# Reordering the side work of a selective-scan layer

**Trace summary.** How to read it: one execution, slowest core, us unless ns; L and a number is a source line. 1 busy time by engine, 2 the same in 40 slices (tenths; PEclk the granted TensorE clock), 3 DMA queues, 4 the chain that set the end, 5 groups by cost and what they waited for, 6 DMA issues and landing times. The chain is left out here.

```text
span 4444.9 us, 52813 instructions
## 1 busy us (share of the span) xinstructions
PE 3716.9 (84%) x12614; PEld 1305.1 (29%) x12710; DVE 3507.9 (79%) x5399; ACT 2335.5 (53%) x3576; POOL 2102.2 (47%) x1358
## 2 busy tenths in 40 slices
PE   3877877877878788787877589999999969999999
PEld 1222222222222222222222223333333324444444
DVE  2888888988889888888885278888888857766776
ACT  2665565656665565555663146666666633333332
POOL 2777777777777777777775112222222220000000
PEclk7888888888888888888887679999999979999999
DMA  3111111111111111111111111111111100000000
GB/s 114 56 45 58 62 49 42 58 58 56 42 46 58 63 45 43 59 60 54 41 50 48 72 59 49 39 58 58 54 44 48 58 29 3 8 5 5 5 7 8
DMA packets 104363, 201.81 MB, mean 45 GB/s; under 512 B 7406, under 2 KB 30846, under 8 KB 103710
## 3 DMA queue, kind: packets, MB, share of 16 engines
q1 hardware_dynamic: 104094, 199.47, 12.9%
HBM read 161.22 MB, written 37.29 MB: 45 GB/s over the span
## 5 line engine op out<-in xcount | busy, mean ns | idle before, releaser
L1009 POOL TENSOR_TENSOR state<-state,c_rep 128x1024 f32<-128x1024 f32 x512 | 1220.2, 2389 | 462.1 <-DVE state L854 434.4
L854 DVE TENSOR_TENSOR_SCAN state<-decay,p_drive 128x1024 f32<-128x1024 f32 x512 | 1170.8, 2287 | 57.2 <-DVE p_drive L846 13.7
L687 ACT ACTIVATE decay<-dt_rep,a_neg 128x511 f32<-128x511 f32 x1030 | 671.0, 710 | 347.1 <-DVE state L854 309.4
L1692 DVE TENSOR_REDUCE row_max<-p_scores 128x1 f32<-128x512 f32 x1088 | 683.2, 679 | 138.9 <-PE p_scores L1438 136.9
L1586 ACT ACTIVATE probs_T<-p_scores_T 128x512 f32<-128x512 f32 x1024 | 562.2, 598 | 322.7 <-PE p_scores_T L1456 318.0
L450 PE MATMUL p_y<-state,w 128*32 128x512 f32 x2064 | 636.3, 700 | 84.6 <-DVE p_drive L846 72.5
L846 DVE TENSOR_TENSOR p_drive<-dtu_rep,p_b 128x1024 f32<-128x1024 f32 x512 | 627.3, 1225 | 93.8 <-DMA dtu_rep<-dt_scratch 28.9
L1438 PE MATMUL p_scores<-k_stack,q_stack 72*128 72x512 bf16 x1088 | 441.2, 417 | 35.0 <-DMA q_stack<-q_k_scratch 19.6
L1456 PE MATMUL p_scores_T<-q_stack,k_stack 75*128 75x512 bf16 x1024 | 403.5, 404 | 50.2 <-DMA q_stack<-minus_max_parts 37.9
L439 PE MATMUL p_b<-b_parts,pick_b 128*128 128x512 bf16 x418 | 184.9, 443 | 272.7 <-DVE p_drive L846 260.0
L2165 ACT ACTIVATE gated<-p_gate 128x512 f32<-128x512 f32 x272 | 162.4, 597 | 408.2 <-PE p_gate L2077 403.3
(11 more groups left out here) (231 smaller groups left out, 4815.5 us busy)
## 6 DMA issues: line engine op xcount, KB each, us to landing
c_rep<-c_scratch SPq DMA_DIRECT2D x136, 256.0 KB
dt_rep<-dt_scratch SPq DMA_DIRECT2D x132, 256.0 KB
dtu_rep<-dt_scratch SPq DMA_DIRECT2D x132, 256.0 KB
k_stack<-q_k_scratch SPq DMA_DIRECT2D x216, 96.0 KB
q_stack<-q_k_scratch SPq DMA_DIRECT2D x216, 96.0 KB
dt_scratch<-dt_dtu SPq DMA_DIRECT2D x34, 512.0 KB, 5.4
q_k_scratch<-q_k_parts SPq DMA_DIRECT2D x36, 384.0 KB, 2.8
w<-w_in SPq DMA_DIRECT2D x1, 4456.0 KB, 14.1
```

The source lines that it names most:

```text
L687: nc.scalar.activation(dA[:, i % RA, 1:], dt_rep[:, k % 2, i % 2, 1:], ACT.Exp, scale=a_neg[:, i:i + 1]).then_inc(decayed.sem, 1)
L854: nc.vector.tensor_tensor_scan(flat(pair(hs, j)), flat(pair(dA, j)), flat(p_dr[:, :, :]), 0.0, ALU.mult, ALU.add).then_inc(scanned.sem, 1)
L1009: nc.gpsimd.tensor_tensor(pair(hs, j), pair(hs, j), crep[:, j % NG0, :].unsqueeze(1).broadcast_to([P, 2, T]), ALU.mult)\
L1692: nc.vector.tensor_reduce(mx[:, j, h:h + 1], p_s[i % 3][:, :], AX.X, ALU.max).then_inc(maxed.sem, 1)
```

**Starting point.**

| what | before |
|---|---|
| median of 3 runs | 4457.94 us |
| profiled execution, its time and its span | 4446.67 us, 4444.9 us |
| TensorE, VectorE busy | 84%, 79% of the span |
| ScalarE, GpSimd busy | 53%, 47% of the span |
| drive product on VectorE (L846) | 512 of 1225 ns each |
| scan on VectorE (L854) | 512 of 2287 ns each |

**Reference program.**

```python
# selective scan: 256 channels (d), 32 states (n)
xn = _rmsnorm(x, norm_w)
u, z = jnp.split(jnp.einsum('bld,ed->ble', xn, in_proj_w), 2, axis=-1)
u = jax.nn.silu(_causal_depthwise_conv(u, conv_w, conv_b))
dt, Bm, Cm = jnp.split(jnp.einsum('bld,ed->ble', u, x_proj_w), [DT_RANK, DT_RANK + D_STATE], axis=-1)
dt = jax.nn.softplus(jnp.einsum('blr,dr->bld', dt, dt_proj_w) + dt_proj_b)
# for each position t:  h = exp(dt*A)*h + dt*B*u ;  y = sum_n h*C
y = _selective_scan(u, dt, A, Bm, Cm, D_param)
out = x + jnp.einsum('ble,de->bld', y * jax.nn.silu(z), out_proj_w)
...
# FFN, 128 -> 512 -> 512 -> 512 -> 128; _tlin is a product and a scale for each output
h = jax.nn.silu(_tlin(x, w1_w, w1_s)) * _tlin(x, w2_w, w2_s)
h = jax.nn.gelu(_tlin(h, h1_w, h1_s), approximate=False)
h = jax.nn.gelu(_tlin(h, h2_w, h2_s), approximate=False)
return _tlin(h, w3_w, w3_s)
```

**Change tried.** Only the half-steps at which side work stands in the four streams change. In `feed` the FFN's input statistics go from half-step 18 to 21, its first products from 24 to 30 to 28 to 34, its gates from 34, 36, 38, 40 to 41, 44, 47, 50, the first hidden products from 41 to 54 to 51 to 61. In `feed_end` the second hidden products go from 0 to 13 to 4 to 14, the last product from 17 to 18. In `prepare` x, dt, B, C and softplus move two half-steps back. No operation is added, removed or resized.

```diff
@@ -531,12 +531,12 @@
                 project_u(s, 0, at - 15)
             if at in (20, 21, 22, 23):
                 project_u(s, 1, at - 20)
-            if at == 25:
+            if at == 27:
                 project_x(s, b)
-            if at in (27, 29):
-                project_dt(s, (at - 27) // 2)
-            if at in (32, 33):
-                project_bc(s, b, at - 32)
+            if at in (29, 31):
+                project_dt(s, (at - 29) // 2)
+            if at in (34, 35):
+                project_bc(s, b, at - 34)
             if at in (42, 44):
                 project_z(s, (at - 42) // 2)
 
@@ -547,24 +547,24 @@
                 project_out(s, b, at - 12, last_step)
 
         def feed(s, at):
-            if at == 22:
+            if at == 25:
                 f_turn(s)
-            if at in (24, 26, 28, 30):
-                f_first(s, (at - 24) // 2)
-            if at in (33, 35, 37, 39):
-                f_second(s, (at - 33) // 2)
-            if at in (41, 42, 45, 46, 49, 50, 53, 54):
-                m, k = divmod((41, 42, 45, 46, 49, 50, 53, 54).index(at), 2)
+            if at in (28, 30, 32, 34):
+                f_first(s, (at - 28) // 2)
+            if at in (39, 42, 45, 48):
+                f_second(s, (at - 39) // 3)
+            if at in (51, 52, 54, 55, 57, 58, 60, 61):
+                m, k = divmod(at - 51, 3)
                 f_hidden1(s, m, 2 * k)
                 f_hidden1(s, m, 2 * k + 1)
 
         def feed_end(s, at):
-            if at in (0, 1, 4, 5, 8, 9, 12, 13):
-                m, k = divmod((0, 1, 4, 5, 8, 9, 12, 13).index(at), 2)
+            if at in (4, 5, 7, 8, 10, 11, 13, 14):
+                m, k = divmod(at - 4, 3)
                 f_hidden2(s, m, 2 * k)
                 f_hidden2(s, m, 2 * k + 1)
-            if at in (17, 18):
-                f_third(s, at - 17)
+            if at in (18, 19):
+                f_third(s, at - 18)
 
         for at in range(NT):
             prepare(0, 0, at)
@@ -719,36 +719,36 @@
                 read_uz(s, b, (19, 24).index(at))
             if at == 24:
                 silu_u(s, b)
-            if at == 26:
+            if at == 28:
                 read_x(s)
-            if at in (28, 30):
-                read_dtp(s, b, (at - 28) // 2)
-            if at == 30:
+            if at in (30, 32):
+                read_dtp(s, b, (at - 30) // 2)
+            if at == 32:
                 softplus_exp(s, b)
                 softplus_ln(s, b)
-            if at == 34:
+            if at == 36:
                 read_bc(s, b)
             if at in (43, 45):
                 read_uz(s, b, NH + (at - 43) // 2)
 
         def feed(s, at):
-            if at == 20:
+            if at == 23:
                 f_normalize(s)
-            if at == 23:
+            if at == 26:
                 f_copy(s)
-            if at in (25, 27, 29, 31):
-                f_read(f1_ready, f1_read, "w1_s", g2_gelu, s - 1, s, (at - 25) // 2)
-            if at == 31:
+            if at in (29, 31, 33, 35):
+                f_read(f1_ready, f1_read, "w1_s", g2_gelu, s - 1, s, (at - 29) // 2)
+            if at == 35:
                 f_activate(s, f1_read, f_silu, fr, ACT.Silu)
-            if at in (43, 47, 51, 55):
-                f_read(g1_ready, g1_read, "h1_s", f_gated, s, s, (at - 43) // 4)
-            if at == 55:
+            if at in (53, 56, 59, 62):
+                f_read(g1_ready, g1_read, "h1_s", f_gated, s, s, (at - 53) // 3)
+            if at == 62:
                 f_activate(s, g1_read, g1_gelu, fg, ACT.Gelu)
 
         def feed_end(s, at):
-            if at in (2, 6, 10, 14):
-                f_read(g2_ready, g2_read, "h2_s", g1_gelu, s, s, (at - 2) // 4)
-            if at == 14:
+            if at in (6, 9, 12, 15):
+                f_read(g2_ready, g2_read, "h2_s", g1_gelu, s, s, (at - 6) // 3)
+            if at == 15:
                 f_activate(s, g2_read, g2_gelu, fg, ACT.Gelu)
 
         for at in range(NT):
@@ -881,17 +881,17 @@
         def prepare(s, b, at):
             if at == 0:
                 a_stat(s)
-            if at == 37:
+            if at == 39:
                 softplus_mask(s, b)
 
         def feed(s, at):
-            if at == 18:
+            if at == 21:
                 f_stat(s)
-            if at in (34, 36, 38, 40):
-                f_gate(s, (at - 34) // 2)
+            if at in (41, 44, 47, 50):
+                f_gate(s, (at - 41) // 3)
 
         def feed_end(s, at):
-            if at == 20:
+            if at == 24:
                 f_out_stats(s)
 
         def mix_end(s, b, at):
@@ -1048,25 +1048,25 @@
         def prepare(s, b, at):
             if at == 0:
                 a_scales(s, b)
-            if at == 31:
+            if at == 33:
                 softplus_kept(s)
-            if at == 33:
+            if at == 35:
                 softplus_sub(s)
-            if at == 34:
+            if at == 36:
                 softplus_add(s)
-            if at == 36:
+            if at == 38:
                 split_b(s, b)
-            if at == 38:
+            if at == 40:
                 dt_sum(s, b)
-            if at == 39:
+            if at == 41:
                 dt_times_u(s, b)
 
         def feed(s, at):
-            if at == 18:
+            if at == 21:
                 f_scales(s)
 
         def feed_end(s, at):
-            if at == 21:
+            if at == 25:
                 f_add(s)
 
         def mix_end(s, b, at):
```

**After the run.** Run time went down by 2.4%.

| what | after |
|---|---|
| median of 4 runs | 4348.06 us (4345.89 to 4354.97) |
| kernel before, median of its 4 runs beside them | 4454.17 us |
| ratio of the times, 95% interval | 0.9762 (0.9735 to 0.9789) |
| profiled execution, its time and its span | 4354.97 us, 4353.2 us |
| VectorE, TensorE busy | 80%, 85% of the span |

A forecast was written before the change was run, and what follows sets the result against it. VectorE was taken to set the pace, about 3.7 us per pair of half-steps; of about 9.0 us of waits a block some 8 us should go in 16 blocks, about 125 us, giving 4335 us, between 4300 and 4395 us.

The forecast's parts named there:

- Both waits that it named: On VectorE, 4.75 us for the FFN's first gate and 4.26 us for its input statistics, about 9.0 us a block.
- the 125 us that it expected to go: Whole kernel: some 8 us of VectorE's waiting should go from each of 16 blocks, about 125 us.
- The statistics: VectorE's wait for GpSimd's residual sum: one more pair, 3.7 us, in front of the statistics, about 0.3 us should remain.
- The gate: VectorE's wait for ScalarE's silu: gate moves back seven half-steps, silu four; 0 to 1 us of waiting expected.
- ScalarE's extra table load: Between softplus and silu: one more decay with a table load, some 2.6 us; the 3.2 us mask stays ahead of the gate.
- TensorE has nearly two pairs of lead, so the six pairs should pass without a stop: First hidden products in six pairs in place of eight, 1.98 us a half-step at the fast clock: no stop.
- The slower way: TensorE's clock falls in the packed stretch, b products come late, time ends near 4620 us; slower given 0.05.
- up to 19 us: Lateness of the b products per block if TensorE's clock falls, products taking 2.08 us for two instructions in place of four.

**Why the prediction was right.**

**The sum.** The time came out at 4348 us, forecast was 4335 us in a range of 4300 to 4395 us. Both waits that it named did go: VectorE's wait for the FFN's first gate, and that for the statistics of the FFN's input. A block (one sequence, 64 half-steps in 32 pairs) has this account, from the waits and rows between 600 and 2200 us: the gate's wait from 4.75 to 0.09 us, the statistics' wait from 4.26 to 0.58 us, the softplus mask, an operation of VectorE, from 3.20 to 2.52 us, and against that the wait for the second half of y (the scan's output, which TensorE sums) from 0.55 to 2.93 us. That is 4.66 + 3.68 + 0.68 - 2.38 = 6.64 us, times 16 blocks 106 us; measured are 106 us (4454.17 to 4348.06). From the first to the last drive product the two profiles differ by 108.1 us, which the account explains. That it meets the measured 106 us to the microsecond is chance: the two profiled executions differ by 91.7 us only, since the changed one took 17.9 us longer behind the layer (2081.3 against 2063.4 us), for which no run gives a cause; in the eight kernels profiled this part took 2063 to 2092 us. Luck is also in how near the forecast came: the 125 us that it expected to go became 133 us of waits gone and 11 us from the mask, which it didn't foresee, less 38 us for y, which it didn't foresee either.

**The statistics.** The step was that three half-steps put one more pair of 3.7 us ahead of them and leave a rest of 0.3 us. The rest is 0.58 us. With the statistics alone put back the kernel took 4402.5 us and VectorE waited 4.27 us a block ahead of them again. This term was right in cause and size.

**The gate.** The step was that the gate moves back by seven half-steps and the silu, ScalarE's operation that it waits for, by four, so that the gate no longer waits. The size was right, the cause was not: with the gates put back to three half-steps behind the silu, as close as in the kernel before, the kernel took 4343.6 us and waited 0.2 us for the silu in 12 blocks. What went is the lateness of the silu itself. Before, ScalarE's stream had the second read of dt, the exponential, a table load and the logarithm directly ahead of it, and it ended 12.9 us after the scan of the pair that it belongs to (1039.68 against 1026.83); now it ends 6.5 us after (998.55 against 992.02). Moving x, dt, B, C and softplus alone, out of its way, took the wait for the silu away, but the second gate then waited 3.0 us a block for TensorE, which waited for dt, and the kernel took 4429.5 us. Moving the FFN alone, again with the gates three half-steps behind the silu, took 4348.1 us, with 0.74 us a block left of the wait. So the FFN's move carries the gain. The move of x, dt and softplus on top of it, with the gates as near, made the layer 14.3 us shorter in the profiles (2163.4 against 2177.7 us) and the time the same within its interval. ScalarE's extra table load, 1.28 us a block, which the forecast named, is there and delays nothing on VectorE.

**TensorE.** The step "TensorE has nearly two pairs of lead, so the six pairs should pass without a stop" was right as far as it goes: the packed first hidden products ran at the full clock but for their first half-step in 5 of 16 blocks, and VectorE never waited for B. But it looked at the spreading of B alone, which has that lead. The last sum over states of a block has none: it stands in TensorE's stream behind two half-steps of second hidden products, and VectorE asks for it at half-step 7. This is the term that was left out, 2.4 us a block or 38 us, and it is a matter of the clock. With no FFN products left in half-steps 0 and 1, TensorE waits for VectorE there, and the next stretch begins at a lower clock (0.69 granted in the stretch where before it was 1.00). In one block the same rows took 7.15 us in place of 5.14, and the wait grew by just these 2.0 us; in the block ahead of it they took 7.97 us, 2.83 us more, and the wait grew by 2.82 us. Before, a slow stretch (0.50) lay earlier, where VectorE didn't wait for it, and the products of half-steps 0 and 1 ended it. With useless products put into the empty half-steps the kernel did more work and took 4324.1 us; in a block with the stretch at the full clock the wait was 0.56 us, in one with the stretch at 0.74 it was 2.14 us, with the same work in the same order. With the second hidden products alone put back to half-steps 0 to 13 the wait fell to 1.0 us a block, and the time to 4329.0 us.

**The slower way** that the forecast named, a clock that falls in the packed stretch, didn't happen there beyond that first half-step, for which VectorE didn't wait. It happened in the stretch that the packing emptied. Its price was about right by its own rows: eight half-steps at 4.16 in place of 1.98 us are 17.4 us a block, against the "up to 19 us" that it gave.

**What made up for it.** 11 us (0.68 us x 16) came from the mask, which was not moved for this: it now starts later within an operation of GpSimd that holds it up (1.44 us of that left where it was 2.11 us), as the last section shows.

The main cause of the measured outcome is thus the later place of the FFN in all four streams, which takes 133 us of waits from VectorE (8.34 us x 16); 38 us of that are given back by TensorE's lower clock at the start of each block, and 11 us are added by the shorter mask.

**What to carry to other kernels.**

When an engine sets the pace and waits for side work, look for what stands ahead of that work in its own stream before adding distance behind it, and try each part of a move alone: here the FFN's part gave all of the gain by itself, and the other part alone gave 33 us. When TensorE's side work is packed closer, ask what runs in the stretch that becomes empty, and which result is asked for soon after it; in the changed kernel the same products took 1.25 to 1.83 times as long there (4.62 against 3.70 us, 1.92 against 1.05 us). Check each meeting of two streams by itself: a lead of two pairs at one says nothing about another further down the same stream.

**What the runs showed of the hardware.**

TensorE's granted clock fell from 1.00 to 0.50, from the level of 2.4 GHz to that of 1.2 GHz, when, after a packed stretch, the engine waited 2.06 and 2.44 us for VectorE with some 1.4 us of products between: it was 0.95 from 1054.8 to 1056.3 us, 0.50 from 1056.3 to 1061.1 and 1.00 again from 1063.0 (the 0.78 and 0.69 above are means over longer stretches). The four instructions of a pair's sum took 1.92 us in place of 1.05 us at the lower level. Four added products at half-step 1 left the stretch behind them at 1.00 in 7 of 16 blocks and not in the others. The Trainium skill, TensorE: Matmul & The Clock Gate, section "HAM oscillation — how this bites in real kernels", describes the same pattern for waits on DMA, in which each burst of products behind such a wait begins slowly. The traces here agree, with waits on VectorE and with 7.15 us against 5.14 us for one such burst.

The softplus mask on VectorE, an operation with two inputs in SBUF, took 3.20 us a block before, 2.52 us after and 1.75 us with the gates near the silu, in means. Its end follows GpSimd's. The kernel before and the changed kernel (each: GpSimd's operation that was under way, the mask, GpSimd's next):

```profile
1044.35 2.35 POOL L981 TENSOR_TENSOR dt_dtu<-dt_dtu,layer_out 128x1024 f32<-128x1024 f32 x1
...
1044.59 3.19 DVE L837 SCALAR_TENSOR_TENSOR z<-dt_dtu,z 128x1024 f32<-128x1024 f32 x1
...
1046.66 3.32 POOL L1009 TENSOR_TENSOR state<-state,c_rep 128x1024 f32<-128x1024 f32 x1
```

```profile
999.07 2.35 POOL L1009 TENSOR_TENSOR state<-state,c_rep 128x1024 f32<-128x1024 f32 x1
...
999.99 2.50 DVE L837 SCALAR_TENSOR_TENSOR z<-dt_dtu,z 128x1024 f32<-128x1024 f32 x1
...
1001.38 3.33 POOL L981 TENSOR_TENSOR dt_dtu<-dt_dtu,layer_out 128x1024 f32<-128x1024 f32 x1
```

The mask ends 1.08 us after GpSimd's operation in the first (1047.78 and 1046.70) and 1.07 us after it in the second (1002.49 and 1001.42), and GpSimd's next operation, otherwise 2.35 us, takes 3.32 and 3.33 us. So the mask's length is set by how far GpSimd's operation has come when the mask starts: in all 128 blocks of the eight profiles the mask ended about 1.08 us after the operation that was under way (1.077 to 1.093 us), and it took from 1.20 us (0.11 us of that operation left) to 3.24 us (2.16 us left). The Trainium skill, SBUF — State Buffer, section "Who interferes with whom", says that a VectorE instruction with two SBUF inputs contends with a GpSimd instruction that reads SBUF, and calls the port pair that the two share an exclusive lock. All 128 blocks agree; none has the mask at a moment at which GpSimd was idle, so its undisturbed length was not measured.
